# First edge layer of a graph kernel: edge weight moved from the fp32 one-hot to the gathered rows, which are split into three bf16 parts

## Chip, cores, metric

The program runs on one core of a Trainium2 chip. The metric is the device time of one execution, in microseconds (us).

## What is computed

Four graph layers over 50000 nodes and 50000 edges (sorted by destination) with rows of 48 numbers. Only the first layer's edge sum is touched by the change. Cut to that:

```python
logits = e[:, 0]
ex = jnp.exp(logits - seg_max[dst])
seg_sum = jax.ops.segment_sum(ex, dst, num_segments=N)
a = ex / seg_sum[dst]
msg = soft_label[src] * a[:, None]
rst = jax.ops.segment_sum(msg, dst, num_segments=N)
```

The third and fourth layer (`layer` 1 and 2 in the kernel's edge code) are sums of gathered rows over the same edges, without a weight for each edge.

## The kernel before

Edges are cut into 392 tiles of 128 (one edge for each partition). A step of the loop takes U = 8 tiles, as two groups `g` of Q = 4 tiles; there are IT = 49 steps, so 98 groups in a layer. Group n is step `it = n // 2`, half `g = n % 2`. As the edges are sorted by destination, one tile touches only a short window of node columns: W = 2 blocks of 128 nodes in groups 0 to 33, 3 in groups 34 to 67 and 4 in groups 68 to 97 (`SEGS`, `segments`).

For each group, four engines work in a ring, each with its own program and with semaphores between them:

- **POOL** (`gathers`, L718 to L732): for each tile an indirect DMA that gathers 128 table rows into `gat` (K0 = 81 fp32 numbers in the first layer: 48 features, a one and 32 further numbers; 48 in the later ones). Between the second and the third gather of a group it copies the indices of the next group (L721); that copy waits until the gathers that last used the index buffer have landed. `free0` (L800 on) holds back the first gather of group n until PE has done group n-2 (`s_mm[0]`) and until SP has stored the further numbers of that buffer (`s_vs`).
- **DVE** (`edges`, L1822 on): `produce` builds for each tile a one-hot matrix, 128 edges by W*128 nodes, by comparing `iota` with the edge's own column. In the first layer it is fp32 and already multiplied by the weight `wcol` (L1830). `parts` (L1837) does nothing in the first layer; in the later ones it splits the fp32 rows into three bf16 numbers whose sum is the row: the upper 16 bits of the row read in place (`gath_`), the upper 16 bits of the rest (`resth`), and `low`. `combine` (L1850) adds the products from PSUM to the accumulator ACC.
- **PE** (`group0`, L1234; `group2`, L1381): for each tile and each of the W blocks, one-hot transposed times rows, into PSUM. In the first layer one fp32 matmul of 49 columns (48 features and the one, which gives the sum of weights). In the later ones three bf16 matmuls of 48 columns that accumulate; layer 1 has one more, of one column, for the degree (L1390).
- **SP** (`side0`, L563): stores the 32 further numbers of each gathered group (L567) and, once in a step, writes zeros into four tables (L570, four DMAs of 200 KB), for the next layer.

DVE's order in a step is: `produce` and `parts` of the step's second group, `combine` of its first, `produce` and `parts` of the next step's first group, `combine` of the second. Two sets of buffers (g = 0 and 1) exist for rows, one-hots and PSUM. `link` makes DVE wait for its own last instruction.

Of the kernel before, what the change touches and what calls it, by code (L numbers as in the profile page):

```python
# [6 lines left out]
BF16 = mybir.dt.bfloat16  # L7
FP16 = mybir.dt.float16
ALU = mybir.AluOpType
# [3 lines left out]
P = 128  # L13
# [8 lines left out]
U = 8  # L22
IT = T // U
Q = 4
W = 4
# [4 lines left out]
C0 = H + 1  # L30
# [19 lines left out]
PARTS = 3  # L50
# [52 lines left out]
def is_reg(v):  # L103
    return not isinstance(v, int)


def wait(eng, sem, v):

    if is_reg(v) or v > 0:
        eng.wait_ge(sem, v)  # L110
# [72 lines left out]
def past(layer):  # L183

    return 2 * IT * max(layer - 1, 0)
# [6 lines left out]
def segments(eng, body):  # L192

    for n, (a, b, w) in enumerate(SEGS):
        body(a, w, w)
        with eng.Fori(a + 1, b - 1) as i:
            body(i, w, w)
        body(b - 1, w, SEGS[n + 1][2] if n + 1 < len(SEGS) else None)


def build(nc, x, src, dst, attr, ew, ew1, ntype, nvec, W1, b1, W2, b2, emb, adaptW, gamma, beta,
          L2W, L2b, L3W, L3b, L3g, L3be, out):
    ctx = ExitStack()
    with ctx:
        def sb(name, shape, dt=F32):
            return ctx.enter_context(nc.sbuf_tensor(name, shape, dt))

        def sem(name):
            return ctx.enter_context(nc.semaphore(name))
# [29 lines left out]
        relc = sb("relc", [P, T])  # L239
        wcol = sb("wcol", [P, T])  # L240
# [7 lines left out]
        iota = sb("iota", [P, W * P], FP16)  # L248
# [31 lines left out]
        A1 = sb("A1", [P, AW])  # L280
# [32 lines left out]
        def cut(n):  # L313
            nonlocal o
            o += n
            assert o <= AW, o
            return A1[:, o - n:o]

        gat = cut(U * K1).rearrange("p (k c) -> p k c", k=U)
# [2 lines left out]
        low = A1[:, 3900:3900 + U * H // 2].bitcast(BF16).rearrange("p (k c) -> p k c", k=U)  # L322
        gath_, resth = (v.rearrange("p k c -> p (k c)").bitcast(BF16)[:, 1::2].rearrange("p (k c) -> p k c", k=U) for v in (gatf, rest))
        split = (gath_, resth, low)
        oneh = sb("oneh", [P, U, W * P], BF16)
        oneh0 = cut(U * W * P).rearrange("p (k c) -> p k c", k=U)
        zero = cut(U * C1)
        S0 = U * K1
        drow = [A1[:, S0 + Q * P * a:S0 + Q * P * (a + 1)] for a in range(2)]
# [61 lines left out]
        psum = ctx.enter_context(nc.psum_tensor("psum", [P, 8, 512], F32))  # L391
# [39 lines left out]
        s_ga = [sem(f"s_ga{k}") for k in range(U)]  # L431
# [16 lines left out]
        s_oh, s_mm, s_cm = ([a, b, b] for a, b in ((sem(n + "0"), sem(n + "2")) for n in ("s_oh", "s_mm", "s_cm")))  # L448
# [5 lines left out]
        s_std = sem("s_std")  # L454
        s_y0, s_e0 = sem("s_y0"), sem("s_e0")
        s_agg = sem("s_agg")
        s_sp = sem("s_sp")
        s_na2, s_ntp2, s_ncp2, s_nmm2, s_nrd, s_nrd2, s_nx = (sem(n) for n in (
            "s_na2", "s_ntp2", "s_ncp2", "s_nmm2", "s_nrd", "s_nrd2", "s_nx"))
        s_t3 = sem("s_t3")  # L460
# [673 lines left out]
        def _(pe):  # L1134
            tile = [slice(k * P, (k + 1) * P) for k in range(U)]
# [44 lines left out]
            for a in range(5):  # L1180
                for b in range(4):
                    n = P if b < 3 else U
# [45 lines left out]
            for b in range(4):  # L1228
                n = P if b < 3 else U
# [4 lines left out]
            def group0(it, g, W):  # L1234
                n = it * 2 + g
                wait(pe, s_cm[0], n - 1)
                for k in range(Q):
                    pe.wait_ge(s_oh[0], it * U + g * Q + k + 1)
                    pe.wait_ge(s_ga[g * Q + k], it * 16 + 16)
                    for w in range(W):  # L1240
                        at = ((k % 2) * W + w) * C0
                        mm = pe.matmul(psum[:, 2 * g + k // 2, at:at + C0], oneh0[:, g * Q + k, tile[w]],  # L1242
                                       gat[:, g * Q + k, 0:C0], start=True, stop=True)
                mm.then_inc(s_mm[0], 1)

            def body0(it, w, _):
                group0(it, 0, w)
                group0(it, 1, w)
# [239 lines left out]
        def _(dve):  # L1488
            own = Own(dve, s_dv)
            V = nc.vector  # L1490

            def link(ins):

                dve.wait_ge(s_dv, own.add(ins))
# [5 lines left out]
            def tick(v):  # L1500
                if is_reg(v):
                    dve.sem_inc(s_tick)
# [309 lines left out]
            def bases(i, n):  # L1812

                _, js = nc.values_load_multi_w_load_instructions(
                    base[0:1, bass.ds(i, n)], engines=[mybir.EngineType.DVE], min_val=0, max_val=T - 1,
                    skip_runtime_bounds_check_because="the preparation clamps the nodes that they come from to 0 .. N - 1")
                return list(js)
# [4 lines left out]
            def edges(layer):  # L1822
                def produce(it, g, W):
                    n = it * 2 + g
                    if is_reg(it) or it > 0:
                        dve.wait_ge(s_mm[layer], n * 1 - 1 + past(layer))
                    for k in range(Q):
                        i = it * U + g * Q + k
                        if layer == 0:
                            V.tensor_scalar(oneh0[:, g * Q + k, 0:W * P], iota[:, 0:W * P], relc[:, bass.ds(i, 1)],  # L1830
                                            wcol[:, bass.ds(i, 1)], ALU.is_equal, ALU.mult).then_inc(s_oh[0], 1)
                        else:
                            V.tensor_scalar(oneh[:, g * Q + k, 0:W * P], iota[:, 0:W * P], relc[:, bass.ds(i, 1)], None,  # L1833
                                            ALU.is_equal).then_inc(s_oh[layer], 1)

                def parts(it, g):
                    n = it * 2 + g  # L1837
                    if layer == 0:
                        return
                    for k in range(Q):  # L1840
                        dve.wait_ge(s_ga[g * Q + k], it * 16 + 16 + 16 * IT * layer)
                    if is_reg(it) or it > 0:
                        dve.wait_ge(s_mm[layer], n * 1 - 1 + past(layer))
                    tick(it)
                    ts = slice(g * Q, g * Q + Q)
                    link(V.tensor_tensor(rest[:, ts, :], gatf[:, ts, :], gath_[:, ts, :], ALU.subtract))  # L1846
                    V.tensor_tensor(low[:, ts, :], rest[:, ts, :], resth[:, ts, :], ALU.subtract).then_inc(s_sp, 1)  # L1847

                def combine(it, g, W, js):
                    n = it * 2 + g  # L1850
                    dve.wait_ge(s_mm[layer], n * 1 + 1 + past(layer))
                    for k in range(Q):
                        C = C0 if layer < 2 else H
                        a = acc0[:, bass.ds(js[k], W), 0:C]
                        at = (k % 2) * W * C0
                        ps = psum[:, 2 * g + k // 2, at:at + W * C0].rearrange("p (w c) -> p w c", c=C0)[:, :, 0:C]
                        link(V.tensor_tensor(a, a, ps, ALU.add))  # L1857
                    dve.sem_inc(s_cm[layer])

                def body(it, w, after):  # L1860
                    own.renew()
                    produce(it, 1, w)
                    parts(it, 1)
                    js = bases(it * U, U)
                    combine(it, 0, w, js[0:Q])
                    if after is not None:
                        produce(it + 1, 0, after)
                        parts(it + 1, 0)
                    combine(it, 1, w, js[Q:U])
                    own.renew()  # L1870
                produce(0, 0, SEGS[0][2])
                parts(0, 0)
                segments(dve, body)
                residual(layer)
# [506 lines left out]
```

## Time and profile before

| | us |
|---|---|
| median of 3 runs (3795.12 to 3799.6) | 3795.72 |
| profiled execution, its own time | 3797.52 |
| its span, first to last instruction | 3795.8 |
| PE busy (matmuls) | 2238.4 |
| DVE busy | 2402.1 |
| POOL busy | 1855.7 |
| ACT busy | 683.1 |

The span is what lies between the first and the last instruction that the profiler recorded; the execution's own time is 1.7 us more. No engine is busy for the whole span, because the kernel is a row of stages with different limits. The first edge layer is one of them. Line numbers (L1242) are those of the kernel before. In the busy times, matmuls are pipelined and their ends are modelled. An fp32 matmul leaves two records in the profile, a bf16 matmul one.

### The profile page before, as it was taken

How to read it: one execution, taken by the hardware profiler on the slowest of the kernel's cores; microseconds unless marked ns; L12 is line 12 of the kernel's file. 1: busy time of each engine (PE TensorE's matmuls, PEld its weight loads, DVE VectorE, ACT ScalarE, POOL GpSimd, SP SyncE). 2: the span in 40 equal slices, each digit the busy share in tenths (PEclk: the TensorE clock that was granted, in tenths of full speed). 3: DMA queues.
4: the chain of work that ended last, by engine and by line, in shares of the span. 5: the costliest groups of instructions: out<-in, count | busy, mean ns of one | idle time of the engine just before them, and what ended most of it. 6: DMA issues, size and time to landing. Idle time of an engine off the chain costs nothing.

```text
span 3795.8 us, 68891 instructions
## 1 busy us (share of the span) xinstructions
PE 2238.4 (59%) x17741; PEld 1850.7 (49%) x17742; DVE 2402.1 (63%) x6724; ACT 683.1 (18%) x1680; POOL 1855.7 (49%) x1973
## 2 busy tenths in 40 slices
PE   3657899940058666776589522344588822333587
PEld 2456899940036555665355322334477711233454
DVE  6454555568877666777388845555677745556667
ACT  1310000025522111121145400000133300000043
POOL 0257776620048888888300077777200077777300
PEclk9755555555555576777799855555555555555698
DMA  3744444321167788998354211111011111111013
GB/s 104 246 121 119 118 121 107 95 61 54 54 135 132 131 153 153 162 164 134 101 183 154 95 19 19 19 19 18 14 31 29 31 22 19 19 19 19 9 29 72
DMA packets 593863, 313.58 MB, mean 83 GB/s; under 512 B 481512, under 2 KB 547095, under 8 KB 593784
## 3 DMA queue, kind: packets, MB, share of 16 engines
q1 hardware_dynamic: 499144, 266.59, 25.9%
q0 software_dynamic: 94080, 45.66, 10.8%
q8 instruction: 34, 0.56, 0.1%
q10 hardware_dynamic: 560, 0.40, 0.0%
q14 instruction: 45, 0.37, 0.0%
HBM read 185.76 MB, written 126.71 MB: 82 GB/s over the span
## 4 chain that ended last, share of the span: by engine, by line
DMA 12%; DVE 12%; issue 11%; PE 7%; POOL 5%; ACT 3%; DVEq 1%; POOLq 1%; ACTq 1%; SPq 0%
DMA A<-tab,idx 12%; POOL A L731 4%; PE psum L1393 2%; PE psum L1441 2%; PE psum L1472 1%; ACT A L1064 1%; DVE A L1917 1%; DVE A L1909 1%; DVE A L1906 1%; POOL idx L721 1%; ACT X L1093 1%; DVE A L2231 1%; DVE A L2320 1%; DVE A L2234 1%; DVE A L2141 1%
## 5 line engine op out<-in xcount | busy, mean ns | idle before, releaser
L731 POOL DMA_INDIRECT A<-tab,idx x1176 | 1139.5, 969 | 418.0 <-issue 281.6
L822 POOL DMA_INDIRECT agg<-ACC x392 | 613.2, 1564 | 154.2 <-issue 129.4
L1857 DVE TENSOR_TENSOR ACC<-ACC,psum 128x98 f32 (+5 forms) x1176 | 357.6, 304 | 372.7 <-PE psum L1242 188.7
L1242 PE MATMUL psum<-A 128*128 128x49 f32 x2320 | 522.6, 414 | 68.7 <-DVE A L1830 43.9
L1393 PE MATMUL psum<-A,oneh 128*128 128x48 bf16 x6960 | 346.5, 214 | 363.0 <-DVE A L1847 358.8
L1242 PEld LDWEIGHTS psum<-A 128*128 128x128 f32 x2320 | 505.6, 330 | 85.6 <-DVE A L1830 55.5
L1393 PEld LDWEIGHTS psum<-A,oneh 128*128 128x128 bf16 x6960 | 323.7, 116 | 375.7 <-issue 375.7
L721 POOL COPY idx<-gsrc 128x4 int32 (+1 forms) x294 | 59.8, 203 | 687.2 <-DMA tab<-ACC 348.7
L1390 PE MATMUL psum<-oneb,oneh 128*128 128x1 bf16 x1160 | 176.7, 179 | 356.4 <-DVE A L1847 353.6
L1390 PEld LDWEIGHTS psum<-oneb,oneh 128*128 128x128 bf16 x1160 | 137.8, 119 | 369.6 <-issue 340.0
L1833 DVE TENSOR_SCALAR oneh<-iota,relc 128x256 bf16<-128x256 f16 (+2 forms) x784 | 204.0, 328 | 101.4 <-DVE ACC L1857 61.2
L1260 PE MATMUL psum<-ident,ACC 128*80 128x128 f32 x196 | 53.8, 371 | 288.9 <-DMA ACC<-srcemb 288.6
L1282 PE MATMUL psum<-ACC,oneh 128*128 x1168 | 219.1, 356 | 3.9 <-issue 1.6
L1846 DVE TENSOR_TENSOR A<-A 128x192 f32<-128x192 f32 x196 | 70.4, 359 | 223.3 <-DMA A<-tab,idx 222.8
L1830 DVE TENSOR_SCALAR A<-iota,relc,wcol 128x256 f32<-128x256 f16 (+2 forms) x392 | 165.2, 483 | 53.5 <-DVE ACC L1857 53.3
L1413 PE MATMUL psum<-bd,oneh 97*128 97x96 f32 (+1 forms) x784 | 181.9, 426 | 23.8 <-DVEq L2256 21.1
L1282 PEld LDWEIGHTS psum<-ACC,oneh 128*128 128x128 bf16 x1168 | 150.8, 129 | 87.2 <-issue 34.4
L1413 PEld LDWEIGHTS psum<-bd,oneh 97*128 97x128 f32 (+1 forms) x784 | 171.0, 330 | 44.2 <-ACT oneh L1084 42.0
L1292 PE MATMUL psum<-wsm,ACC 97*128 97x96 f32 x392 | 92.5, 381 | 168.1 <-ACT ACC L993 168.0
L1260 PEld LDWEIGHTS psum<-ident,ACC 128*80 128x80 f32 x196 | 32.2, 184 | 290.7 <-issue 288.0
L1292 PEld LDWEIGHTS psum<-wsm,ACC 97*128 97x128 f32 x392 | 79.6, 284 | 185.6 <-issue 155.1
L1300 PEld LDWEIGHTS psum<-ACC 128*128 128x128 f32 x784 | 146.1, 278 | 14.7 <-DVEq L2058 13.5
(330 smaller groups left out, 4007.9 us busy)
## 6 DMA issues: line engine op xcount, KB each, us to landing
agg<-A SPq DMA_DIRECT2D x196, 200.0 KB
ACC<-agg SPq DMA_DIRECT2D x112, 350.0 KB, 5.2
A<-srcrow SPq DMA_DIRECT2D x49, 512.0 KB
A<-tab,idx POOLq DMA_INDIRECT x1176, 2.4
tab<-ACC SPq DMA_DIRECT2D x49, 324.0 KB, 2.2
tabh<-oneh SPq DMA_DIRECT2D x28, 504.0 KB, 2.9
A<-relrow SPq DMA_DIRECT2D x49, 256.0 KB
ACC<-tabh SPq DMA_DIRECT2D x15, 720.0 KB
```

Source lines behind the costliest of these rows:

```text
L731: pool.indirect_dma_start(to(g * Q + k), None, table[:, :], bass.IndirectOffsetOnAxis(ap=idx[:, g, k:k + 1], axis=0)).then_inc(s_ga[g * Q ...
L822: pool.indirect_dma_start(aggs[k][:, :], bass.IndirectOffsetOnAxis(ap=tgt[o][:, k:k + 1], axis=0), osum[o][:, k, 0:C1], None, compute_op=A ...
L1242: mm = pe.matmul(psum[:, 2 * g + k // 2, at:at + C0], oneh0[:, g * Q + k, tile[w]], gat[:, g * Q + k, 0:C0], start=True, stop=True)
L1282: mm = pe.matmul(psum[:, 4 + 2 * g + k // 2, (k % 2) * (RS - 1):(k % 2 + 1) * (RS - 1)], oht[g][:, a, tile[k]], HBU[:, bass.ds(j + (s * NB ...
L1292: mm = pe.matmul(psum[:, 2 + g, a * 2 * H:(a + 1) * 2 * H], hid[g][:, tile[a]], W2BD, start=True, stop=True)
L1300: mm = pe.matmul(psum[:, 2 + g, at:at + CM], eqm[g][:, k, :], msg[g][:, k, 0:CM], start=True, stop=True)
L1390: pe.matmul(psum[:, 2 * g + k // 2, at + H:at + C0], oneh[:, g * Q + k, tile[w]], oneb[:, 0:1], start=True, stop=True)
L1393: mm = pe.matmul(psum[:, 2 * g + k // 2, at:at + H], oneh[:, g * Q + k, tile[w]], split[b][:, g * Q + k, :], start=b == 0, stop=b == PARTS ...
L1413: mm = pe.matmul(psum[:, bank, 2 * k * H:2 * (k + 1) * H], to[:, tile[k]], wgt, start=True, stop=True)
L1830: V.tensor_scalar(oneh0[:, g * Q + k, 0:W * P], iota[:, 0:W * P], relc[:, bass.ds(i, 1)], wcol[:, bass.ds(i, 1)], ALU.is_equal, ALU.mult). ...
L1833: V.tensor_scalar(oneh[:, g * Q + k, 0:W * P], iota[:, 0:W * P], relc[:, bass.ds(i, 1)], None, ALU.is_equal).then_inc(s_oh[layer], 1)
L1857: link(V.tensor_tensor(a, a, ps, ALU.add))
```

## The change

In the first edge layer the one-hots become bf16, hold only 0 and 1, and lie in the buffer `oneh` of the later layers. `parts` now does three DVE operations for each group in that layer: rows times weight (`wrow`, 49 columns of 4 tiles, 196 numbers for each partition), then the rest after the upper 16 bits, then the low part. PE waits for `s_sp0`, which is raised after them, and multiplies three bf16 parts for each tile and block, accumulating. The old one-hot space in A1 holds the new buffers. The code, first of `group0` on PE, then of `produce` and `parts` on DVE:

```diff
 def group0(it, g, W):
     n = it * 2 + g
     wait(pe, s_cm[0], n - 1)
+    pe.wait_ge(s_sp0, n * 1 + 1)
     for k in range(Q):
         pe.wait_ge(s_oh[0], it * U + g * Q + k + 1)
-        pe.wait_ge(s_ga[g * Q + k], it * 16 + 16)
         for w in range(W):
             at = ((k % 2) * W + w) * C0
-            mm = pe.matmul(psum[:, 2 * g + k // 2, at:at + C0], oneh0[:, g * Q + k, tile[w]],
-                           gat[:, g * Q + k, 0:C0], start=True, stop=True)
+            for b in range(PARTS):
+                mm = pe.matmul(psum[:, 2 * g + k // 2, at:at + C0], oneh[:, g * Q + k, tile[w]],
+                               split0[b][:, g * Q + k, :], start=b == 0, stop=b == PARTS - 1)
     mm.then_inc(s_mm[0], 1)
...
-if layer == 0:
-    V.tensor_scalar(oneh0[:, g * Q + k, 0:W * P], iota[:, 0:W * P], relc[:, bass.ds(i, 1)],
-                    wcol[:, bass.ds(i, 1)], ALU.is_equal, ALU.mult).then_inc(s_oh[0], 1)
-else:
-    V.tensor_scalar(oneh[:, g * Q + k, 0:W * P], iota[:, 0:W * P], relc[:, bass.ds(i, 1)], None,
-                    ALU.is_equal).then_inc(s_oh[layer], 1)
+V.tensor_scalar(oneh[:, g * Q + k, 0:W * P], iota[:, 0:W * P], relc[:, bass.ds(i, 1)], None,
+                ALU.is_equal).then_inc(s_oh[layer], 1)
...
-if layer == 0:
-    return
 for k in range(Q):
     dve.wait_ge(s_ga[g * Q + k], it * 16 + 16 + 16 * IT * layer)
 if is_reg(it) or it > 0:
     dve.wait_ge(s_mm[layer], n * 1 - 1 + past(layer))
 tick(it)
 ts = slice(g * Q, g * Q + Q)
+if layer == 0:
+    link(V.tensor_tensor(wrow[:, ts, :], gat[:, ts, 0:C0],
+                         wcol[:, bass.ds(it * U + g * Q, Q)].unsqueeze(2).to_broadcast([P, Q, C0]), ALU.mult))
+    link(V.tensor_tensor(wrest[:, ts, :], wrow[:, ts, :], wrowh[:, ts, :], ALU.subtract))
+    V.tensor_tensor(wlow[:, ts, :], wrest[:, ts, :], wresth[:, ts, :], ALU.subtract).then_inc(s_sp0, 1)
+    return
```

DVE's program at the start of the loop over the steps with W = 4, before (`s_mm0` is raised by PE at the end of a group):

```order
L1830 ISA [waits s_mm0]
L1830 TENSOR_SCALAR A<-iota,relc,wcol 128x512
L1830 ISA
L1830 TENSOR_SCALAR A<-iota,relc,wcol 128x512
L1830 ISA
L1830 TENSOR_SCALAR A<-iota,relc,wcol 128x512
L1830 ISA
L1830 TENSOR_SCALAR A<-iota,relc,wcol 128x512
L1814 ISA
L1814 TENSOR_LOAD base
L1851 REGISTER_ALU
L1857 ISA [waits s_mm0]
```

and with the change, from the last one-hot on (`s_ga4` to `s_ga7` are raised when a gather has landed, `s_dv` is DVE's own):

```order
L1834 TENSOR_SCALAR oneh<-iota,relc 128x512
L1840 ISA
L1846 REGISTER_ALU [waits s_ga7,s_mm0,s_ga6,s_ga4,s_ga5]
L1846 TENSOR_TENSOR A<-A,wcol 128x196
L1848 TENSOR_TENSOR A<-A 128x196 [waits s_dv]
L1849 TENSOR_TENSOR A<-A 128x196 [waits s_dv]
L1819 ISA
L1819 TENSOR_LOAD base
L1856 REGISTER_ALU
L1862 ISA [waits s_mm0]
```

Three operations and a wait for all four gathers now stand ahead of the `combine` of the group before.

PE's program at the start of the same loop, before:

```order
L1238 ISA [waits s_cm0]
L1239 ISA [waits s_oh0]
L1242 MATMUL psum<-A 128x49 [waits s_ga0]
L1242 MATMUL psum<-A 128x49 x3
L1238 REGISTER_ALU
L1242 MATMUL psum<-A 128x49 [waits s_ga1,s_oh0]
L1242 MATMUL psum<-A 128x49 x3
```

and with the change:

```order
L1241 REGISTER_ALU [waits s_cm0]
L1243 ISA [waits s_sp0]
L1247 MATMUL psum<-A,oneh 128x49 [waits s_oh0]
L1247 MATMUL psum<-A,oneh 128x49 x11
L1243 REGISTER_ALU
L1247 MATMUL psum<-A,oneh 128x49 [waits s_oh0]
L1247 MATMUL psum<-A,oneh 128x49 x11
```

A tile with W = 4 has 12 matmuls in place of 4, and the group's first one waits for all four gathers and the three operations on DVE, where before each tile waited for its own gather.

## Rows read from the trace of the kernel before

**Rows 1.** Busy times of windows: window, length, engines (instructions), clock, DMA share, GB/s.
```profile
240.00:405.00 165.00, 125.69 (x492) 112.54 (x492) 75.80 (x248) 0.00 (x0) 123.81 (x154) 0.50 0.46 117
410.00:585.00 175.00, 171.07 (x778) 167.94 (x777) 93.55 (x258) 0.00 (x0) 136.33 (x164) 0.50 0.46 119
605.00:780.00 175.00, 175.00 (x822) 175.00 (x822) 87.10 (x204) 0.00 (x0) 109.06 (x129) 0.50 0.37 95
...
3400.00:3545.00 145.00, 57.13 (x1287) 53.80 (x1288) 87.78 (x272) 0.00 (x0) 109.12 (x135) 0.50 0.13 19
```

**Rows 2.** Waits from 605 to 780: who waits for whom, us, times, longest.
```profile
DVE ACC L1857 <- PE psum L1242: 61.7, 26, 2.9
```

**Rows 3.** Timeline of POOL, first layer: index copies of groups 3, 34 and 68.
```profile
239.72 0.20 POOL L721 COPY idx<-gsrc 128x4 int32 x1
...
405.92 0.18 POOL L721 COPY idx<-gsrc 128x4 int32 x1 [0.21 <-issue]
...
588.87 0.19 POOL L721 COPY idx<-gsrc 128x4 int32 x1
```

**Rows 4.** Timeline of POOL, `layer` 2: index copies of groups 34, 68 and 97.
```profile
3215.89 0.20 POOL L721 COPY idx<-gsrc 128x4 int32 x1
...
3393.21 0.19 POOL L721 COPY idx<-gsrc 128x4 int32 x1
...
3548.81 0.19 POOL L721 COPY idx<-gsrc 128x4 int32<-128x4 int32 x1
```

**Rows 5.** Timeline of POOL, `layer` 2, W = 4: start, length, instruction, idle before.
```profile
3474.39 0.95 POOL L731 DMA_INDIRECT A<-tab,idx  x1 [0.30 <-issue]
3476.03 0.98 POOL L731 DMA_INDIRECT A<-tab,idx  x1 [0.70 <-issue]
...
3478.34 0.19 POOL L721 COPY idx<-gsrc 128x4 int32 x1
...
3479.97 0.95 POOL L731 DMA_INDIRECT A<-tab,idx  x1 [0.30 <-issue]
```

**Rows 6.** Timeline of DVE, the same stretch.
```profile
3472.05 0.36 DVE L1846 TENSOR_TENSOR A<-A 128x192 f32<-128x192 f32 x1 [1.16 <-DMA A<-tab,idx]
3472.44 0.36 DVE L1847 TENSOR_TENSOR A<-A 128x192 bf16<-128x192 f32 x1
...
3477.15 0.36 DVE L1846 TENSOR_TENSOR A<-A 128x192 f32<-128x192 f32 x1 [0.43 <-DMA A<-tab,idx]
```

**Rows 7.** Timeline of PE, the same stretch.
```profile
3472.93 2.14 PE L1393 MATMUL psum<-A,oneh 128*128 128x48 bf16 x48 [3.41 <-DVE A L1847]
3478.04 2.14 PE L1393 MATMUL psum<-A,oneh 128*128 128x48 bf16 x48 [2.98 <-DVE A L1847]
```

**Rows 8.** Gathers (L731) from 240 to 405: length in ns (min/median/max) and landing.
```profile
L731 POOL DMA_INDIRECT A<-tab,idx x124: 947/952/1036, 240.1 to 404.8; - x124
...
DMA to landing us min/median/max: 2.4/2.5/3.4
```

**Rows 9.** The same from 605 to 780.
```profile
DMA to landing us min/median/max: 2.4/2.5/2.8
```

**Rows 10.** The same from 3230 to 3390, `layer` 2.
```profile
L731 POOL DMA_INDIRECT A<-tab,idx x123: 940/949/1047, 3231.8 to 3389.7; - x123
...
DMA to landing us min/median/max: 2.3/2.4/2.6
```

**Rows 11.** Timeline of DVE: first and last work of the first layer, then of `layer` 1.
```profile
232.30 2.67 DVE L1830 TENSOR_SCALAR A<-iota,relc,wcol 128x256 f32<-128x256 f16 x8
...
800.22 1.86 DVE L1857 TENSOR_TENSOR ACC<-ACC,psum 128x196 f32 x4 [4.96 <-PE psum L1242]
...
2179.93 0.88 DVE L1833 TENSOR_SCALAR oneh<-iota,relc 128x256 bf16<-128x256 f16 x4
...
2700.52 1.86 DVE L1857 TENSOR_TENSOR ACC<-ACC,psum 128x196 f32 x4 [0.53 <-PE psum L1393]
```

More of the change, by code:

```diff
@@ L324, in build @@
         split = (gath_, resth, low)
+        wrow, wrest = (A1[:, 3500 + 400 * a:3500 + 400 * a + U * C0].rearrange("p (k c) -> p k c", k=U) for a in range(2))
+        wlow = A1[:, 4300:4300 + U * C0 // 2].bitcast(BF16).rearrange("p (k c) -> p k c", k=U)
+        wrowh, wresth = (v.rearrange("p k c -> p (k c)").bitcast(BF16)[:, 1::2].rearrange("p (k c) -> p k c", k=U) for v in (wrow, wrest))
+        split0 = (wrowh, wresth, wlow)
         oneh = sb("oneh", [P, U, W * P], BF16)
-        oneh0 = cut(U * W * P).rearrange("p (k c) -> p k c", k=U)
+        cut(U * W * P)
         zero = cut(U * C1)
@@ L456, in build @@
         s_agg = sem("s_agg")
-        s_sp = sem("s_sp")
+        s_sp0, s_sp = sem("s_sp0"), sem("s_sp")
         s_na2, s_ntp2, s_ncp2, s_nmm2, s_nrd, s_nrd2, s_nx = (sem(n) for n in (
```

## The prediction

> **What bounds the kernel now.** I read the busy times of windows first, to see in which stage the change lies and what is full there. The first edge layer runs from 232.30 us (DVE's first one-hots) to 800.22 + 1.86 = 802.08 us, 569.8 us [rows 11]. PE is busy for 171 of 175 us where W = 3 and for all of 175 us where W = 4, at a granted clock of 0.50, the 1.2 GHz level, while DVE is half idle there; where W = 2 PE is busy for 126 of 165 us [rows 1]. The waits say the same: with W = 4, DVE waits 61.7 us for the fp32 matmuls [rows 2]. There, 822 records took 175 us, 0.213 us each, and a group with W = 4 leaves 4 * 4 * 2 = 32 of them: 6.81 us a group.
>
> Next, the pace of groups with W = 2 and 3, from POOL's index copies, one for each group: (405.92 - 239.72) / 31 = 5.36 us with W = 2 and (588.87 - 405.92) / 34 = 5.38 us with W = 3 [rows 3]. W hardly counts there, so it is not PE that sets these; POOL's gathers do, and what they wait for. `layer` 2 works in the changed way, with two DVE operations in place of three, and paces at 5.22 us with W = 3 and (3548.81 - 3393.21) / 29 = 5.37 us with W = 4 [rows 4]. So the change can win where W = 4, and hardly elsewhere.
>
> What sets that 5.37? The timelines give a ring over two groups, as each buffer is used by every second group. From the start of a group's last gather to the first part on DVE: 3477.15 - 3474.39 = 2.76 us [rows 5, 6]. From there to the first matmul: 3478.04 - 3477.15 = 0.89 [rows 6, 7]. The 48 matmuls: 2.14. From the end of the last (3472.93 + 2.14 = 3475.07) to the gather that it sets free at 3476.03: 0.96 [rows 5, 7]. From this gather to the last of its group: 3479.97 - 3476.03 = 3.94 [rows 5]. The sum is 10.69 for two groups, 5.35 each, which is the 5.37 measured. I rest the forecast on this ring.
>
> **The change, part by part.**
>
> PE: a group with W = 4 has 48 bf16 matmuls of 49 columns in place of 32 fp32 records. 48 of 48 columns took 2.14 us [rows 7]; times 49/48 that is 2.18, against 6.81. With W = 3, 36 take 1.64; with W = 2, 24 take 1.09. PE is then no longer full anywhere in the layer.
>
> DVE: three operations of 196 numbers for each group. The trace has none with a weight; the nearest rows are subtractions of 192, 0.36 us long, spaced 0.39 [rows 6]. The third adds 0.39; from below, nothing excludes that it is as cheap as the others' 0.36, and from above I take twice, 0.78, for the broadcast weight and the strided rows. The one-hots get cheaper: 2.67 / 8 = 0.33 us each in fp32, 0.88 / 4 = 0.22 in bf16, with W = 2 [rows 11]. They lie beside DMA waits either way and I count nothing. DVE has room: in `layer` 2 the shorter spacing of two `parts`, 3477.15 - 3472.05 = 5.10, held 0.43 us of idling for a DMA, the longer one more [rows 6]. With 0.39 on top nothing much is left in the shorter one: cover for 0.04 us, no more. If a step takes longer, PE starts a group late by the excess.
>
> The wait of PE for all four gathers: before, PE began a tile when its own gather had landed. Now a group's matmuls are all behind the last landing. This is in the ring.
>
> The ring in the first layer: 2.76 + (0.89 + 0.39) + 2.18 + 0.96 + 3.94 = 11.12 with W = 4, so 5.56 us a group. With W = 3 it is 10.58, 5.29; with W = 2, 10.03, 5.02, both under the paces of now. What makes these 5.36 and 5.38 stays: the longest landing is 3.4 us there, against 2.6 in `layer` 2 [rows 8, 10], and DMA is busy at 0.46 against 0.13 [rows 1]; SP's zero writes share the DMA engines. With W = 4, where the gathers now come slower, the longest is 2.8 [rows 9]. If one of a step's two groups lands 0.9 us late and the whole of it enters the ring, the paces are (11.12 + 0.9) / 2 = 6.0 with W = 4 and 5.74 with W = 3. From below, they are those of `layer` 2: 5.37 and 5.22. As the late group only holds back its own ring, and the other one's can catch up, I stay near the ring's own sum: 5.60 with W = 4, 5.40 with W = 3, 5.36 with W = 2.
>
> The sum: group 68's index copy starts at 588.87. The copy for group 69 comes a pace later, 5.38, in the middle of group 68's gathers, and from a copy to the last gather behind it are 3479.97 - 3478.34 = 1.63 us [rows 5]. So that gather starts at 595.9, plus 2.76 and 1.28: the first matmul with W = 4 at 599.9, plus 0.7 for 34 groups at 5.40 instead of 5.38. Then 29 * 5.60 = 162.4, the last group's 2.18, some 0.15 to the start of `combine` and its 1.86: the end is 767.2, against 802.08: -34.9 us. A check from the side: `layer` 1, with the same loop and one more matmul but two DVE operations, took 2702.38 - 2179.93 = 522.5 us [rows 11]; plus what the first layer paces above the 5.22 of a later layer with W = 2 and 3 [rows 4] (34 * 0.14 + 34 * 0.18 = 11) that is 533.5, so -36. I take -35.
>
> Nothing follows from the layer's end: the stage behind it starts on DVE as now, and PE's clock is at 0.50 both under full load here and in `layer` 2's bf16 stretch [rows 1], so I see no reason for another clock. From the profiled execution, 3797.52 - 35 = 3762.5; the median of the runs is 1.8 us below that execution, so the prediction is 3760.7.
>
> **The rivals.**
>
> *The late landing enters the ring in full* (or DVE's cover is gone, which comes to about the same: the third operation at 0.78). Then 6.0 with W = 4 and 5.74 with W = 3: 29 * 0.4 + 34 * 0.34 = 23 us back, 3784. For it: landings of 3.4 us are there already [rows 8]. Against: in this kernel, slower gathers make them 2.8 [rows 9]. Chance 0.20.
>
> *POOL runs as in `layer` 2.* If the bf16 one-hots, shorter on DVE, or earlier frees let the gathers run at 5.22 with W = 2 and 3, and 5.37 with W = 4: 34 * 0.14 + 34 * 0.18 + 29 * 0.23 = 18 us more, 3743. Against: the zero writes and DMA's 0.46 stay. Chance 0.10.
>
> *DVE's operations stop POOL, and the kernel gets slower.* Each group gets three DVE operations that read two tensors from SBUF, 1.08 us in all, right when POOL issues the next gathers. If POOL stood still for that long in each group, all 98 would take 1.08 us more: 106 us against the 35 won, 3867. It decides from 35 / 98 = 0.36 us a group. Against: `layer` 2 has two such operations in every group, and its gathers take 949 ns, those of the first layer, which has none, 952 [rows 8, 10]. Chance 0.06. The Trainium skill, "SBUF — State Buffer", section "Who interferes with whom", has such a rule: a DVE instruction with two SBUF inputs contends with a GpSimd instruction that reads SBUF, and whoever comes second blocks for the whole instruction; it leaves out those that only write. By that rule only POOL's index copies could be held up, and the trace agrees in so far as the gathers' length is the same with and without such operations.
>
> *No visible gain*: PE was full because DVE and POOL were just as late, and W = 4 only falls to some 6.6. Against: with W = 4 DVE waits for PE before `combine` in all of the 26 groups of the stretch [rows 2]. Chance 0.04.
>
> **How the numbers follow.** The forecast has 0.60 and is 3761. Its own range is 3752 to 3770 (paces off by 0.1 in all groups). The range to hold 8 in 10 takes in most of the first two rivals: 3741 to 3787. A measurement of this kernel can tell 0.2%, 7.6 us, from no change. Faster by more: forecast, first and second rival, 0.90. The same: 0.04. Slower: 0.06.
>
> **What would show it.** PE's busy time in the layer falls from some 520 us to some 170, with three records for each tile and block of about 45 ns pace. With W = 4, POOL's index copies are spaced 5.6 us instead of 6.8, with W = 2 and 3 about as now. The three DVE operations take 0.36 us each, spaced 0.39. The layer ends near 767 us, and everything behind it is as long as before. It would be wrong if the copies with W = 2 and 3 came apart by 5.7 or more, if gathers grew longer than 0.95 us beside DVE's operations, or if a later stage changed its length.

## The result, and the profile after

| | before | changed |
|---|---|---|
| median, us | 3797.3 (6 runs, 3795.12 to 3799.65) | 3775.85 (6 runs, 3774.12 to 3781.99) |
| span of the profiled execution | 3795.8 | 3773.2 |

The ratio is 0.9943, with a 95% interval of 0.9933 to 0.9954: 21.5 us faster. The forecast was 35 us faster, 3761, with a range of 3741 to 3787. Sign and place came out, and so did the mechanism where the groups have W = 4; the gain is 0.6 of what was forecast.

Nearly all of the difference lies in the first edge layer. DVE's timeline shows its end and the first instruction of the stage behind it (start, length, instruction, idle before):

```profile
778.19 1.86 DVE L1862 TENSOR_TENSOR ACC<-ACC,psum 128x196 f32 x4 [0.26 <-DVE ACC L1862]
781.67 0.26 DVE L1932 TENSOR_SCALAR A<-ACC 128x14 f32<-128x14 f32 x2 [1.62 <-issue]
```

The layer ends at 780.05, before at 802.08 [rows 11]: 22.0 us earlier, and the whole span is 22.6 us shorter. What lies behind the layer took 2993.7 us before and takes 2993.2 now. So the layer ends 12.8 us later than the 767.2 of the forecast.

The busy times of windows in the changed kernel (columns as in [rows 1]) show PE relieved as forecast:

```profile
240.00:405.00 165.00, 35.77 (x720) 31.87 (x720) 90.20 (x330) 0.00 (x0) 125.28 (x152) 0.50 0.45 117
410.00:580.00 170.00, 51.46 (x1104) 47.52 (x1104) 101.79 (x337) 0.00 (x0) 126.11 (x155) 0.50 0.46 118
600.00:760.00 160.00, 60.11 (x1332) 56.64 (x1328) 100.59 (x301) 0.00 (x0) 113.02 (x137) 0.50 0.43 112
```

With W = 4 PE is busy for 60 of 160 us, where it had been busy all the time. No engine is full any more; POOL is idle the least, 113 of 160 us busy. The waits from 600 to 760 name a ring instead of one engine: DVE waits for gathers, and POOL for matmuls (who waits for whom, us, times, longest):

```profile
DVE A L1846 <- DMA A<-tab,idx: 21.2, 25, 2.5
...
POOL A L735 <- PE psum L1247: 12.5, 10, 1.6
```

The pace is read as in [rows 3], from POOL's index copies of groups 3, 34, 68 and 97:

```profile
238.34 0.20 POOL L725 COPY idx<-gsrc 128x4 int32 x1
...
406.35 0.31 POOL L725 COPY idx<-gsrc 128x4 int32 x1
...
593.97 0.31 POOL L725 COPY idx<-gsrc 128x4 int32 x1
...
763.11 0.19 POOL L725 COPY idx<-gsrc 128x4 int32<-128x4 int32 x1
```

| us a group | before | forecast | changed |
|---|---|---|---|
| W = 2 (31 groups) | 5.36 | 5.36 | (406.35 - 238.34) / 31 = 5.42 |
| W = 3 (34 groups) | 5.38 | 5.40 | (593.97 - 406.35) / 34 = 5.52 |
| W = 4 (29 groups) | 6.68 | 5.60 | (763.11 - 593.97) / 29 = 5.83 |

(Before, the copies ran ahead of PE at first, so that their 6.68 is under PE's 6.81.)

With W = 3 PE had been nearly full as well: it was busy for 171 of 175 us [rows 1], and DVE waited for its matmuls in 33 groups. The waits in the kernel before, from 410 to 585:

```profile
DVE ACC L1857 <- PE psum L1242: 48.5, 33, 3.1
```

PE is relieved there too, and nothing is won, because what takes over is as slow (below).

### The profile page after: what moved, and what is told of

It is laid out like the page before. It is cut to its first block, busy times and chain, and to the rows that moved or that the text cites. A ratio compares the mean times of both kernels' runs of the same rounds, so it can differ in the third digit from the quotient of the medians.

```text
span 3773.2 us, 71665 instructions
## 1 busy us (share of the span) xinstructions
PE 1874.0 (50%) x18901; PEld 1493.2 (40%) x18902; DVE 2444.7 (65%) x7018; ACT 683.7 (18%) x1680; POOL 1850.8 (49%) x1973
## 4 chain that ended last, share of the span: by engine, by line
DMA 12%; DVE 12%; issue 11%; PE 6%; POOL 5%; ACT 3%; DVEq 1%; POOLq 1%; ACTq 1%; SPq 0%
DMA A<-tab,idx 12%; POOL A L735 5%; PE psum L1398 2%; PE psum L1446 2%; PE psum L1477 1%; ACT A L1068 1%; DVE A L1922 1%; DVE A L1914 1%; DVE A L1911 1%; POOL idx L725 1%; ACT X L1097 1%; DVE A L2236 1%; DVE A L2325 1%; DVE A L2239 1%; DVE A L2146 1%
## 5 line engine op out<-in xcount | busy, mean ns | idle before, releaser
L1398 PEld LDWEIGHTS psum<-A,oneh 128*128 128x128 bf16 x6960 | 323.7, 116 | 374.6 <-issue 374.6
L1834 DVE TENSOR_SCALAR oneh<-iota,relc 128x256 bf16<-128x256 f16 (+2 forms) x1176 | 307.0, 327 | 150.4 <-DVE ACC L1862 88.9
L1247 PE MATMUL psum<-A,oneh 128*128 128x49 bf16 x3480 | 162.7, 218 | 405.9 <-DVE A L1849 405.9
L1247 PEld LDWEIGHTS psum<-A,oneh 128*128 128x128 bf16 x3480 | 150.2, 119 | 418.3 <-issue 391.9
L1305 PE MATMUL psum<-ACC 128*128 128x51 f32 x784 | 144.4, 348 | 12.6 <-DVEq L2063 12.6
```

The lines of the kernel that those rows point to most:

```text
L1247: mm = pe.matmul(psum[:, 2 * g + k // 2, at:at + C0], oneh[:, g * Q + k, tile[w]], split0[b][:, g * Q + k, :], start=b == 0, stop=b == PAR ...
L1305: mm = pe.matmul(psum[:, 2 + g, at:at + CM], eqm[g][:, k, :], msg[g][:, k, 0:CM], start=True, stop=True)
L1398: mm = pe.matmul(psum[:, 2 * g + k // 2, at:at + H], oneh[:, g * Q + k, tile[w]], split[b][:, g * Q + k, :], start=b == 0, stop=b == PARTS ...
```

## The experiments

Theory A is the forecast's: the ring over two groups (gather, landing, `parts`, matmuls, next gather) sets the pace with W = 4 and W = 3, with some landings late by SP's zero writes. Its rival, theory B, is that DVE's own work, now three operations more, fills a group's time. All runs were compared with the kernel before on their own chip; from day to day and chip to chip that kernel's median moved between 3795.0 and 3802.6, so ratios are compared, not times. Leaving the zero writes out altogether gives no run to compare, as the next layer then adds to tables that nobody wrote; so they are moved or spread instead.

Paces come from the same index copies as above, in one profiled execution each. "Layer end" is the end of DVE's last `combine` of the layer in that execution. "Late" counts, in the trace of that execution, of the last gathers of groups 3 to 97 (95 gathers), those that landed more than 2.8 us after they were issued. Two runs were repeated: their paces differ by up to 0.06 and 0.10 between the two executions, so a step of 0.10 in one column is at the edge of what a single execution shows. The layer end tells more than the total does: what lies behind the layer took between 2989 and 3000 us in these executions, with no order that follows the edits. The five runs with ratios of 0.9918 to 0.9924 have intervals that overlap the changed kernel's a little; in each of them the layer ends at least 10 us earlier.

| run | ratio to before (95%) | W = 2 | W = 3 | W = 4 | layer end | late |
|---|---|---|---|---|---|---|
| before | 1 | 5.36 | 5.38 | 6.68 | 802.1 | 33 |
| changed | 0.9943 (0.9933 to 0.9954) | 5.42 | 5.52 | 5.83 | 780.1 | 29 |
| changed, again | 0.9947 (0.9931 to 0.9964) | 5.48 | 5.51 | 5.82 | 782.1 | 27 |
| early release | 0.9923 (0.9906 to 0.9939) | 5.45 | 5.52 | 5.51 | 769.6 | 46 |
| PE two parts | 0.9922 (0.9905 to 0.9938) | 5.45 | 5.41 | 5.57 | 769.7 | 37 |
| DVE two operations | 0.9918 (0.9901 to 0.9934) | 5.42 | 5.42 | 5.62 | 769.4 | 38 |
| zeros later | 0.9924 (0.9907 to 0.9940) | 5.27 | 5.42 | 5.68 | 767.2 | 2 |
| before, zeros later | 0.9981 (0.9971 to 0.9990) | 5.15 | 5.31 | 6.66 | 792.0 | 2 |
| early release, zeros later | 0.9886 (0.9869 to 0.9902) | 5.32 | 5.34 | 5.29 | 752.3 | 3 |
| ACT weights, early, zeros later | 0.9878 (0.9862 to 0.9895) | 5.32 | 5.29 | 5.27 | 749.5 | 2 |
| the same, again | 0.9853 (0.9836 to 0.9869) | 5.22 | 5.26 | 5.22 | 744.0 | 1 |
| zeros spread | 0.9921 (0.9904 to 0.9937) | 5.30 | 5.44 | 5.70 | 769.6 | 3 |
| ACT weights, early | 0.9906 (0.9889 to 0.9923) | 5.41 | 5.47 | 5.52 | 764.8 | 46 |

### The ring, term by term: PE, DVE and the release

Early release. In the changed kernel PE no longer reads `gat`; only the first DVE operation and SP's store do. So POOL's first gather of a group need not wait for the matmuls of group n-2.

```diff
-                    pool.wait_ge(s_mm[0], n * 1 - 1)
+                    pool.wait_ge(s_wr, n * 1 - 1)
...
                         link(V.tensor_tensor(wrow[:, ts, :], gat[:, ts, 0:C0], ...))
+                        dve.sem_inc(s_wr)
```

Expected:

> POOL's first gather of a group now waits for the first DVE operation (rows times weight) of group n-2 and no longer for its matmuls. Theory A (the ring gather - landing - parts - matmuls - gather over two groups sets W = 3 and 4): that ring shortens by 0.8 + 2.18 us, drops under POOL's own pace, and the index copies are spaced 5.1 to 5.4 us for every W: some 0.15 * 34 + 0.5 * 29 = 20 us less than the changed kernel, about 3756. Theory B (DVE is the bound: its own work of a step fills the step): spacing with W = 4 stays at 5.8, time within 4 us of 3776.

Measured: 3769.63 against 3798.29. With W = 4 the pace falls from 5.83 to 5.51, 9 us in 29 groups, and the layer ends 10.5 us earlier; with W = 2 and 3 the pace stays. So the way through the matmuls does bind with W = 4, as theory A has it, and theory B's unchanged 5.8 is out; but the expected fall to 5.1 with small W did not come. Something outside the PE ring holds all three at 5.5. Part of it is the zero writes (below): 46 last gathers are late here, more than in the changed kernel. The rest stays open.

PE two parts. The third part is left out of the product.

```diff
-                        for b in range(PARTS):
+                        for b in range(2):
```

> PE multiplies only the first two of the three parts in the first layer (the third is left out of the sum); DVE still makes all three. PE's time in a group falls by 0.73 us with W = 4, 0.55 with W = 3. Theory A: half of that leaves the pace, 0.36 * 29 + up to 0.27 * 34, 10 to 18 us less than 3776. Theory B: within 3 us of 3776.

Measured: 3768.27 against 3798.29, and -0.26 us a group with W = 4, -0.11 with W = 3, less than the half of the 0.73 and 0.55 that theory A expects (0.36 and 0.27). In the changed kernel PE was busy for little over a third of the time with W = 4, and less work on it still shortens the layer: it is a link in the ring, not a full engine.

DVE two operations. The low part is not made.

```diff
-                        link(V.tensor_tensor(wrest[:, ts, :], wrow[:, ts, :], wrowh[:, ts, :], ALU.subtract))
-                        V.tensor_tensor(wlow[:, ts, :], wrest[:, ts, :], wresth[:, ts, :], ALU.subtract).then_inc(s_sp0, 1)
+                        V.tensor_tensor(wrest[:, ts, :], wrow[:, ts, :], wrowh[:, ts, :], ALU.subtract).then_inc(s_sp0, 1)
...
-        split0 = (wrowh, wresth, wlow)
+        split0 = (wrowh, wresth, wresth)
```

> The third DVE operation of the first layer is left out (PE multiplies the second part twice, so the sum is not exact); PE has as much work as before. 0.40 us less on DVE in each group. Theory A: half of it leaves the pace with W = 3 and 4, 0.2 * 63 = 12 us less than 3776. Theory B: all of it, 0.4 * 63 = 25 us less.

Measured: 3766.42 against 3798.29, and 5.83 - 5.62 = 0.21 us a group with W = 4: half of the operation's 0.40, as a ring over two groups gives, and not all of it. With W = 3 it is 0.10, at the edge of what one execution shows. The layer ends 10.6 us earlier, nearer theory A's 12 than theory B's 25.

### The late landings: zero writes moved, and spread

In the run "zeros later" SP writes the zeros in the next stage, from another place of A1.

```diff
-                for k in range(TABLES):
-                    sp.dma_start(aggv[k][:, bass.ds(it * (U * C1), U * C1)], zero[:, :]).then_inc(s_zero, 16)
...
             def out0(q):
                 for s in range(2):
                     c = q * 2 + s
+                    for k in range(TABLES):
+                        for h in range(2):
+                            sp.dma_start(aggv[k][:, bass.ds(c * (CH * C1) + h * (7 * C1), 7 * C1)],
+                                         zero[:, 0:7 * C1]).then_inc(s_zero, 16)
                     sp.wait_ge(s_n0, c + 1)
```

> The changed kernel with SP's zero writes of the first layer's loop issued in the next stage instead (from another place of A1, 224 DMAs for 196; result as before). Theory A with late landings: with the zero writes gone from the layer its landings stay under 2.9 us and the paces fall from 5.42, 5.52, 5.83 to 5.1, 5.3, 5.6: 10 + 7 + 7 = 24 us less in the layer; the next stage (DMA share 0.14 now) hides the writes or gets up to 10 us longer. About 3755. If landings do not matter, the layer stays at 548 us and the time is 3776 or more.

Measured: 3767.02 against 3794.99. Paces fall by 0.15, 0.10 and 0.15: 5 + 3 + 4 = 12 us in the layer, half of what was expected. The late last gathers are gone all but two, so what is left of the paces is something else. A few single gathers still land late without any zero write in the layer (up to 3.3 us with W = 2 and 3, up to 3.9 with W = 4). The next stage took the writes for nothing: POOL idles for 272.8 us before its memset there, and 272.9 in the changed kernel.

What is left with W = 4 is the bare ring. POOL, DVE and PE in this run:

```profile
700.85 0.95 POOL L737 DMA_INDIRECT A<-tab,idx  x1 [0.30 <-issue]
...
708.24 0.99 POOL L737 DMA_INDIRECT A<-tab,idx  x1 [1.15 <-issue]
...
712.21 0.96 POOL L737 DMA_INDIRECT A<-tab,idx  x1 [0.30 <-issue]
```
```profile
703.81 0.36 DVE L1848 TENSOR_TENSOR A<-A,wcol 128x196 f32<-128x196 f32 x1 [1.38 <-DMA A<-tab,idx]
```
```profile
705.10 2.18 PE L1249 MATMUL psum<-A,oneh 128*128 128x49 bf16 x48 [4.01 <-DVE A L1851]
```

703.81 - 700.85 = 2.96 for the landing, 1.29 to the first matmul, 2.18, then 708.24 - 707.28 = 0.96, then 712.21 - 708.24 = 3.97: 11.36, or 5.68 us a group, the pace measured. The agreement proves nothing by itself: the five terms run from one last gather to that of the next group but one, so they add up to the distance between the two, whatever bounds it. What shows the ring is that every link waits for the one before: DVE idles 1.38 us until the gather lands, PE idles until DVE's last part, and POOL idles 1.15 us and starts 0.96 us after the last matmul, as in the forecast's rows.

Over groups 68 to 95 the five terms are, on average, 2.88, 1.29, 2.18, 1.01 and 4.03, 11.38 in all. The forecast had 2.76, 1.28, 2.18, 0.96 and 3.94, 11.12. So about half of the 0.26 is the landing, and most of the rest the way from the first to the last gather. In `layer` 2, from which the forecast took its 2.76, the same term averages 2.78 with W = 4. Its rows are 48 numbers long, not 81, which may be the reason; no run tried that.

With W = 3 the matmuls are 0.54 us shorter, and the same ring gives (11.36 - 0.54) / 2 = 5.41; 5.42 was measured. So the ring sets the pace with W = 3 as well. With W = 2 it gives 5.13, and 5.27 was measured.

In the changed kernel itself a late landing looks like this (POOL, DVE, PE and SP, from 679 to 698):

```profile
684.84 0.95 POOL L735 DMA_INDIRECT A<-tab,idx  x1 [0.30 <-issue]
...
693.10 0.95 POOL L735 DMA_INDIRECT A<-tab,idx  x1 [1.17 <-PE psum L1247]
...
697.06 0.95 POOL L735 DMA_INDIRECT A<-tab,idx  x1 [0.31 <-issue]
```
```profile
688.65 0.37 DVE L1846 TENSOR_TENSOR A<-A,wcol 128x196 f32<-128x196 f32 x1 [0.96 <-DMA A<-tab,idx]
```
```profile
689.95 2.18 PE L1247 MATMUL psum<-A,oneh 128*128 128x49 bf16 x48 [3.96 <-DVE A L1849]
```
```profile
682.90 1.90 SPq L574 DMA_DIRECT2D agg<-A  x4
```

The last gather of this group is issued at 684.84, right behind the four zero writes, and DVE starts 3.81 us later, not 2.88. This turn of the ring is then 3.81 + 1.30 + 2.18 + 0.97 + 3.96 = 12.22, 6.11 us a group. The measured 5.83 is an average of such turns and of undisturbed ones: in groups 83 to 93 of the changed kernel no last gather is late, and its turns take 11.23 to 11.48 us, 5.65 a group, as with the zeros moved. The late ones with W = 4 are in groups 68, 70, 72, 78 and 82 above all.

The same move in the kernel before:

> The kernel before with the same move of the zero writes. Theory A: W = 2 falls from 5.36 to 5.1, W = 3 to 5.2 (PE alone needs 5.12), W = 4 stays at 6.8: some 15 us less than before, 3782. The change is then worth more than with the zero writes in the layer (24 to 30 us between this and the changed kernel's twin). If landings do not matter: 3797.

Measured: 3787.64 against 3794.99, 0.9981, half of the expected 15 us (the layer ends 10.1 us earlier); the paces do fall to 5.15 and 5.31 and W = 4 stays at 6.66. Against its twin, 3767.02, the change is worth 20.6 us without zero writes in the layer, about as much as with them: both kernels lose to the writes.

Zeros spread. SP issues two of the four writes behind each group's store.

```diff
-                for k in range(TABLES):
-                    sp.dma_start(aggv[k][:, bass.ds(it * (U * C1), U * C1)], zero[:, :]).then_inc(s_zero, 16)
+                    for k in range(2 * g, 2 * g + 2):
+                        sp.dma_start(aggv[k][:, bass.ds(it * (U * C1), U * C1)], zero[:, :]).then_inc(s_zero, 16)
```

> The changed kernel; SP issues two of the four zero writes after each group's store instead of four after the second. If it is the burst of 800 KB that makes one group in two land late, landings of 3.4 us and more go and the paces come near those with the zeros in the next stage (5.27, 5.42, 5.68): 6 to 9 us less than the changed kernel, 3768. If it is the amount of DMA work and not the burst, both groups of a step now land somewhat late, and the ring of both carries it: 3776 to 3785.

with, on the same chip, the changed kernel once more:

> The changed kernel once more, on the chip of the three runs beside it: 3776, a gain of 0.5 to 0.6%.

Measured: 3772.31 and 3781.41, before 3802.61. The same bytes (112 GB/s from 600 to 740, against 110) in halved bursts give the paces 5.30, 5.44 and 5.70, as good as with no zero writes at all. So it is not the amount of the writes that costs. The landings of all gathers that the trace has from 600 to 740, in the changed kernel (first line) and with the zeros spread (second):

```profile
DMA to landing us min/median/max: 2.4/2.5/3.9
```
```profile
DMA to landing us min/median/max: 2.4/2.5/2.9
```

The longest landing is a poor measure, though: from 410 to 570 it is 4.3 us with the zeros spread, against 3.4 in the changed kernel. What changed is which gather is late. In the changed kernel, of the first groups (g = 0) of the steps 27 of 47 have a late last gather. With the zeros spread none has, but in the second groups (g = 1) 26 of 48 third gathers are late, where it was 3. The last gather, issued a little later, lands in time, and DVE waits for all four. So a burst of two writes does delay gathers, and it is over before the one that counts. Whether the shorter burst or its other place in time did this was not separated: the edit changes both.

### Both together, and who is next

> Both: POOL's gathers wait for DVE's first operation only, and the zero writes are in the next stage. Theory A: W = 2 and 3 at POOL's own 5.1; with W = 4 DVE's own work (5.4 to 5.5 a group, as it no longer idles for a DMA in the run with the early release alone) is the bound: about 3744. If DVE is not the bound then, W = 4 comes to 5.1 too and the time is 3735.

Measured: 3753.62 against 3794.99. With W = 4 the pace is 5.29, so DVE's work does not need the 5.4 to 5.5 that the expectation gave it. I had read DVE as full in the run with the early release, as it hardly idled for a gather there; but part of its time was a gap. DVE's waits from 600 to 740, early release first, then with the zeros moved too:

```profile
DVE ACC L1864 <- issue: 13.3, 13, 1.2
...
DVE A L1847 <- DMA A<-tab,idx: 5.2, 5, 1.6
```
```profile
DVE ACC L1866 <- issue: 7.4, 13, 0.6
```

That gap stands once a step between the last part and `combine`, where DVE loads its column bases into registers: 13.3 / 13 = 1.02 us each with the zero writes, 0.57 without. (In the changed kernel it is 0.74, and 0.58 with the zeros later. What sets it is not shown: in the fastest run it is 0.74 with no zero writes in the layer.) Half of 1.02 - 0.57 is 0.22, as much as the pace fell from 5.51 to 5.29; but the late last gathers went from 46 to 3 in the same run, so the two causes can't be told apart.

ACT weights. ACT multiplies each tile's rows by the weights as they land; DVE keeps two operations.

```diff
+            def weigh(it):
+                for g in range(2):
+                    n = it * 2 + g
+                    for k in range(Q):
+                        act.wait_ge(s_ga[g * Q + k], it * 16 + 16)
+                        if k == 0 and (is_reg(it) or it > 0):
+                            act.wait_ge(s_mm[0], n * 1 - 1)
...
+                        a = act.activation(wrow[:, g * Q + k, :], gat[:, g * Q + k, 0:C0], ACT.Copy,
+                                           scale=wcol[:, bass.ds(it * U + g * Q + k, 1)])
+                    a.then_inc(s_wr, 1)
```

With the zeros moved:

> As the run before, and ACT, idle in this layer, multiplies rows by weights, one instruction for each tile as its gather lands; DVE keeps two operations. DVE's work in a group falls by 0.40 us to about 5.05, under POOL's 5.1: all three paces 5.1 to 5.2, 9 to 12 us less than with DVE's three operations, about 3734. If DVE's work was not what bound W = 4 there, the same time as that run.

Measured: 3748.89 on the chip of the run above (3753.62), pace 5.27 against 5.29 with W = 4: no clear difference, and the intervals overlap. In place of the third operation DVE now waits for ACT, 15.3 us in 26 waits from 600 to 740. So with W = 4 DVE's work was not the bound. With the zeros left in the layer:

> ACT weights the rows, POOL waits for ACT alone, the zero writes stay in the layer. With the early release alone the pace was 5.45 to 5.52 for every W, so DVE's third operation should not matter: within 3 us of that run, 3769. If DVE's work was the bound there, 5 to 10 us less, 3762.

Measured: 3766.77 against 3802.61; 5.52 with W = 4 against the 5.51 of the early release, the same answer for W = 4. The layer does end 4.8 us earlier than there (764.8 against 769.6), 1.5 of which it also starts earlier, and the intervals of the two ratios overlap; so a few us with small W may be won, which these runs do not settle. And the fastest version again:

> The fastest so far (ACT weights, zero writes in the next stage) again: 3749, 1.2% under the kernel before.

Measured: 3746.62 against 3802.61, 0.9853, where the first time it was 0.9878: 1.2 to 1.5% faster than before, two to three times the gain of the change alone.

## Why the prediction was right, and where its sizes were off

- **What bounds.** Right in the outcome: time was won with W = 4 alone, where the 29 intervals between index copies took 193.8 us and now 169.1. The paces with W = 2 and 3 did not fall. The reason given for W = 3, "it is not PE that sets these", was a misreading: PE was busy for 171 of 175 us there and DVE waited for it in 33 groups. That its relief wins nothing is due to the new ring, which gives 5.41 there by its own terms.
- **PE's work.** Right to the row: 2.18 us for 48 matmuls, 0.50 as the granted clock, 163 us busy in the layer (forecast "some 170").
- **DVE's three operations.** Right: 0.36 us each and 1.30 us from the first to the first matmul, forecast 1.28.
- **The ring.** The mechanism was right, its landing mis-sized. "From the start of a group's last gather to the first part on DVE", 2.76, was a row of `layer` 2; in this layer it is 2.88 on average without the zero writes, and 3.81 in the late case shown. 11.12 became 11.38. With W = 3 the forecast's ring was 5.29, "under the paces of now"; it is 5.41 and no longer under them.
- **The late landing.** This is the step that cost most: "I stay near the ring's own sum: 5.60 with W = 4, 5.40 with W = 3". The argument was that the late group only holds back its own ring and the other can catch up, and that slower gathers make the late landing rare, as in the kernel before with W = 4. There 3 of 30 last gathers were late, at a pace of 6.7; in the changed kernel, at 5.8, it is 8 of 30. What was put among the rivals, the late landing in the ring, came in by about a third (0.15 of 0.43 with W = 4). Of the 12.8 us by which the layer ends too late, the pace with W = 4 makes 29 * 0.23 = 6.7, that with W = 3 makes 34 * 0.12 = 4.1, W = 2 another 1.9; start (1.4 us earlier) and tail (1.7 us longer) nearly cancel. The forecast's check from the side, -36, agreed with its -35 but shared this step: it took a later layer's time, which has no zero writes in its W = 4 groups. Its 5.22 for a later layer with W = 2 isn't in [rows 4], which show W = 3; in `layer` 2 it is 5.16.
- **DVE stopping POOL.** It did not: the gathers' median is 952 ns from 240 to 400 as before [rows 8], with three two-input operations in each group. The index copy can be held up. In the changed kernel's timeline:

```profile
653.55 0.36 DVE L1849 TENSOR_TENSOR A<-A 128x196 bf16<-128x196 f32 x1
653.55 0.40 POOL L725 COPY idx<-gsrc 128x4 int32 x1
```

It takes 0.40 us here and 0.20 in most places. In the layer these copies average 0.24 us now and 0.22 before, too little to matter. The cause isn't shown. The Trainium skill, "SBUF — State Buffer", section "Who interferes with whom", says that a DVE instruction with two SBUF inputs contends with GpSimd instructions that read SBUF and not with those that only write. No run here shows such a rule by itself. The gathers did keep their length beside two-input operations. But the trace does not single these out as what lengthens a copy: in the kernel before, 27 of the 28 copies that overlap a one-hot (L1830, one tensor as input) take over 0.25 us, up to 0.37, and in its `layer` 1 and 2 none of the 68 copies that overlap the two-input operation L1847 takes over 0.23.
- **Rest of the program.** Unchanged, as forecast: 2993.7 us before, 2993.2 now.

Left open: why the pace stays at 5.2 to 5.3 in the fastest version. Where nothing holds POOL back, its index copies are 5.12 us apart (239.72 to 244.84 in the kernel before). POOL still waits at times for its own earlier gathers; why was not tried. Open too is what holds the early release at 5.5 for every W.

## What to carry to other kernels

When a full engine is relieved, the next bound may be no engine but a ring through several with two buffers: add its terms from a timeline and divide by the number of groups that it spans; each microsecond cut from any term is then worth at most half, and only until the next limit: here 0.40 us less gave 0.21, 0.73 gave 0.26, and about 3 us gave 0.32. Take each term from the stage itself, as an average over its groups, and ask which gathers the bulk writes of that stage will meet at the new pace. A sum of intervals that follow each other always equals the distance it spans; that a ring binds is read from the waits between its links, and tested by shortening one of them. And a change of operands can free a buffer earlier than the old wait says: here the gather no longer had to wait for the matmuls, and that, with the bulk writes out of the way, was worth about as much again as the change itself (1.1% faster in all, against 0.6% for the change alone).

## What was not expected of the hardware

- Bulk writes delay the small gathers issued while they run, and what this costs depends on which gather they meet, not on their amount: with four writes of 200 KB in a row, 27 of 47 last gathers of the first groups were late; with two and two at the same GB/s none was, but 26 of 48 third gathers of the second groups were.
- The gap on DVE in which it loads registers from SBUF is not constant: 0.57 us to 1.02 us in these runs, and the longest with the zero writes and the early release together. What sets it is open.
